# A graph-attention layer: scores by dot products, sums evacuated in halves, a divisor summed by transfers, and a new order of work

### What does this kernel compute?

```python
type_sum = adj @ x
attn_a = sigmoid(concat([type_sum, x], 1) @ Wa.T + ba)
attn_b = sigmoid(concat([type_sum, x], 1) @ Wb.T + bb)
h = x @ W_sa
scores = (h @ a_sa[0, :256])[:, None] + (h @ a_sa[0, 256:])[None, :]
e = where(adj != 0, exp(-leaky_relu(scores, 0.01)), 0.0)
attn = e / (sum(e, axis=1, keepdims=True) + 1e-05)
x_b = adj @ (x @ W_gcnb) + b_gcnb
g = sigmoid(attn_a * (attn @ h) + attn_b * x_b)
out = layernorm(x + g)
```

### What does the change do?

- Scores: x is no longer transposed. The two score vectors are spread over all partitions, and VectorE takes dot products with x, for the gates too. The high part of x moves from GpSimd to ScalarE, and most of the low part to VectorE.
- Order on TensorE: the adjacency sums of pair k + 1 stand before the edge sums of pair k, and transposes go by pairs. The first adjacency piece is loaded in two halves; 20 transposes of a constant run first.
- Divisor: GpSimd issues, for each pair, a transfer that adds its edge weights to one of two buffers, in place of VectorE's additions. A slot of `e_t` is written again only after its transfer has ended.
- Evacuation: the adjacency sums of a chunk are copied out before its last edge sums are done, each half by its own semaphore.
- Bias: VectorE adds it in the first three chunks; a matmul does in the last.
- End: the last chunk has buffers of its own for each block. ScalarE normalises by scale and shift, but for the last block.

The diff follows, cut to its core; most removed lines are left out, as they stand in the kernel above.

```diff
-LOOK = 4
-A_SLOTS = 8
+AHEAD = 2
+WARM_UP = 20
+A_SLOTS = 6
...
+        PROJECT_AT = (0, 2, 4, 5)
         def blocks_at(k):
             c, at = k // CPAIRS - 1, k % CPAIRS
...
+            return (c, PROJECT_AT.index(at)) if 0 <= c < LAST and at in PROJECT_AT else None
...
+        free_raw = [raw[:, (CHUNKS * GROUPS - 5 + i) % RAW_SLOTS, :, :].rearrange("p b m -> p (b m)")
+                    .rearrange("p (i d) -> p i d", d=d) for i in range(2)]
+        def mix_buf(q):
+            return mix[:, q % 2, :] if q < LAST * BLOCKS else free_raw[0][:, q % BLOCKS, :]
+        def y_buf(q):
+            return y[:, q % 2, :] if q < LAST * BLOCKS else free_raw[0][:, BLOCKS + q % BLOCKS, :]
+        def out_buf(q):
+            return y_out[:, q % 2, :] if q < LAST * BLOCKS else free_raw[1][:, q % BLOCKS, :]
+        def adj_t(u):
+            return tp_bank[u // 2 % 2][:, :].bitcast(BF16)[:, u % 2 * ROWS:(u % 2 + 1) * ROWS]
...
+            sp.dma_start(a_row, a_sa[0:1, :]).then_inc(a_loaded, 16)
             sp.dma_start(w_raw[:, TO_H, :, 0:d], w_sa.rearrange("(k p) n -> p k n", p=P)).then_inc(w_sa_loaded, 16)
...
             for g in range(GROUPS):
                 load_x(g)
...
+                if g == 0:
+                    load_first_piece()
+                else:
+                    load_piece(g)
...
+            def spread_a():
+                pe.wait_ge(ones_zeroth, 1)
+                pe.wait_ge(a_loaded, 16)
+                nc.tensor.matmul(acc[E0][:, :], ones_f[0:1, :], a_row, start=True, stop=True).then_inc(a_in_psum, 1)
+            def spread_vecs():
+                pe.wait_ge(vecs_ready, 2 * KH)
+                for side in range(2):
+                    for k in range(KH):
+                        mm = nc.tensor.transpose(post_bank[0][:, side * d + k * P:side * d + (k + 1) * P],
+                                                 vecs[:, k, side:side + 1].to_broadcast([P, P]), ident_f[:, :])
+                mm.then_inc(v_rows_in_psum, 1)
+            def spread_s_left(g):
+                pe.wait_ge(clip_ready[0], g + 1)
+                if g:
+                    pe.wait_ge(w_row_ready, g)
                 for u in range(GROUP):
...
+                    t = g * GROUP + u
                     mm = nc.tensor.transpose(post_bank[1][:, u * P:(u + 1) * P],
...
+                                             s_clip[:, 0, t:t + 1].to_broadcast([P, P]), ident_f[:, :])
                 mm.then_inc(s_row_in_psum, 1)
...
+            def transpose_adj(k):
...
                 tops = words.rearrange("p (b m two) -> p b m two", b=BLOCKS, two=2)[:, :, :, 1]
...
+                for i in range(2):
+                    at = (2 * k + i) % GROUP
+                    for b in range(BLOCKS):
+                        mm = nc.tensor.transpose(adj_t(2 * k + i)[:, b * P:(b + 1) * P],
+                                                 tops[:, b, at * P:(at + 1) * P], ident_b[:, :])
                 mm.then_inc(adjT_in_psum, 1)
...
+                    if h == 0 and t == T - 1:
+                        mm.then_inc(a0_summed, 1)
                 mm.then_inc(a_used, 1)
...
+            def sum_e_high(k):
                 c = k // CPAIRS
                 pe.wait_ge(e_hi_ready, k + 1)
...
+                for h in range(KH):
+                    if k % CPAIRS == 0 and c:
+                        pe.wait_ge(t_lo_ready, 4 * (c - 1) + 3 + h)
+                    for i in range(2):
+                        t = (2 * k + i) % T
                         for part in (HI, LO):
                             nc.tensor.matmul(acc[E0 + h][:, :], x_parts[:, part, t, h * P:(h + 1) * P],
                                              e_hi[:, k % E_PAIRS, i, :], start=(t == 0 and part == HI), stop=False)
+            def sum_e_low(k):
                 pe.wait_ge(e_lo_ready, k + 1)
...
+                for h in range(KH):
+                    for i in range(2):
+                        t = (2 * k + i) % T
                         mm = nc.tensor.matmul(acc[E0 + h][:, :], x_parts[:, HI, t, h * P:(h + 1) * P],
                                               e_lo[:, k % E_PAIRS, i, :], start=False, stop=(t == T - 1))
+                    if h == 0 and k % CPAIRS == CPAIRS - 1:
+                        mm.then_inc(e0_summed, 1)
                 mm.then_inc(e_used, 1)
...
+                if to == TO_G and c == LAST:
+                    mm = nc.tensor.matmul(bank_[:, 0:GC], bias_pick[:, :], bias_rows[:, :], start=False, stop=True)
                 mm.then_inc((proj_a_in_psum, proj_e_in_psum)[to], 1)
...
+            def sum_adj_pair(k):
                 sum_adj(2 * k)
                 sum_adj(2 * k + 1)
...
+            spread_a()
+            pe.wait_ge(ident_ready, 2)
+            for _ in range(WARM_UP):
+                nc.tensor.transpose(post_bank[1][:, 0:P], ident_f[:, :], ident_f[:, :])
+            spread_vecs()
+            transpose_adj(0)
+            transpose_adj(1)
+            spread_s_left(0)
+            sum_adj_pair(0)
+            for k in range(PAIRS - 1):
+                sum_adj_pair(k + 1)
+                if k + AHEAD < PAIRS:
+                    transpose_adj(k + AHEAD)
+                sum_e_high(k)
+                sum_e_low(k)
+                if k in (2, 4, 6):
+                    spread_s_left(k // 2)
+                at = blocks_at(k)
+                if at is not None:
+                    pc, pb = at
                     q = pc * BLOCKS + pb
...
+                    project(pc, pb, TO_G)
                     if pb == 0:
...
                         denominators(pc)
...
                     if q:
                         pe.wait_ge(mix_ready, q)
                     project(pc, pb, TO_H)
             pe.wait_ge(aq_ready, UNITS)
             pe.wait_ge(t_lo_ready, 4 * LAST + 2)
...
+            for b in range(2):
                 project(LAST, b, TO_G)
...
+            sum_e_high(PAIRS - 1)
+            pe.wait_ge(gb_ready, LAST * BLOCKS)
+            pe.wait_ge(z_ready, LAST * BLOCKS)
             denominators(LAST)
+            sum_e_low(PAIRS - 1)
+            for b in range(2, BLOCKS):
+                project(LAST, b, TO_G)
             pe.wait_ge(mix_ready, LAST * BLOCKS)
+            pe.wait_ge(den_step, 3 * LAST + 1)
             pe.wait_ge(t_lo_ready, 4 * LAST + 4)
             for b in range(BLOCKS):
                 project(LAST, b, TO_H)
...
+            def copy_adj(k):
+                act.wait_ge(adjT_in_psum, k + 1)
+                for u in (2 * k, 2 * k + 1):
+                    if u >= A_SLOTS:
+                        act.wait_ge(a_used, u - A_SLOTS + 1)
+                    nc.scalar.activation(a_t[:, u % A_SLOTS, :], adj_t(u), ACT.Copy).then_inc(a_ready, 1)
+            def scale_adj(k):
+                if k < CPAIRS:
+                    act.wait_ge(exps_ready, k // 2 + 1)
+                for u in (2 * k, 2 * k + 1):
+                    if u >= AQ_SLOTS:
+                        act.wait_ge(e_ready, u - AQ_SLOTS + 1)
+                    nc.scalar.activation(aq_t[:, u % AQ_SLOTS, :], adj_t(u), ACT.Copy,
+                                         scale=q_col[:, u % T:u % T + 1]).then_inc(aq_ready, 1)
...
+            def high_x(first, tiles):
+                act.wait_ge(x_loaded[first // GROUP], 16)
+                ts = slice(first, first + tiles)
+                nc.scalar.activation(x_parts[:, HI, ts, :].rearrange("p t d -> p (t d)"),
+                                     x_sb[:, ts, :].rearrange("p t d -> p (t d)"), ACT.Copy).then_inc(x_hi_ready, 1)
...
+            def high_sums(c, first):
+                if c:
+                    act.wait_ge(proj_a_in_psum if first == A0 else proj_e_in_psum, c * BLOCKS)
+                for h in range(KH):
+                    if first == A0:
+                        act.wait_ge((a0_summed, a_used)[h], (c + 1, (c + 1) * T)[h])
+                    else:
+                        act.wait_ge((e0_summed, e_used)[h], (c + 1, (c + 1) * CPAIRS)[h])
+                    nc.scalar.activation(t_hi[:, first + h, :], acc[first + h][:, :], ACT.Copy).then_inc(t_hi_ready, 1)
...
+            def normalise(q):
+                act.wait_ge(shift_ready, q + 1)
+                if 2 <= q < LAST * BLOCKS:
+                    act.wait_ge(out_stored[q % 2], 16 * (q // 2))
+                nc.scalar.activation(out_buf(q), y_buf(q), ACT.Identity, bias=shift[:, q, :],
+                                     scale=rstd[:, q, :]).then_inc(out_ready, 1)
+            high_x(0, 2)
+            high_x(2, 2)
+            copy_adj(0)
+            copy_adj(1)
+            row_of_w(0)
             exps(0)
...
+            scale_adj(0)
+            scale_adj(1)
+            for k in range(PAIRS):
+                c, at = k // CPAIRS, k % CPAIRS
+                mixed = blocks_at(k - AHEAD - 1)
+                if mixed is not None:
+                    gates(*mixed)
+                if c and at == 0:
...
+                    high_sums(c - 1, A0)
+                if k >= 2:
```

(217 more changed lines are left out.)

493 lines of the change are left out of this document (179 added, 314 removed).

### Where does the old version spend its time?

One profiled execution on the slowest core, in us unless ns is written; L12 is line 12 of the kernel. 1 busy time (PEld: TensorE's weight loads), 2 busy tenths in 40 slices (PEclk: granted clock), 3 DMA queues, 4 the chain that ended last, 5 costly groups with the idle time before them and its releaser, 6 DMA issues.

```text
span 259.3 us, 3602 instructions
## 1 busy us (share of the span) xinstructions
PE 220.1 (85%) x1248; PEld 180.1 (69%) x1248; DVE 165.4 (64%) x288; ACT 138.2 (53%) x250; POOL 50.2 (19%) x84
## 2 busy tenths in 40 slices
PE   0669797979996999999979999999799999963910
PEld 0658686767774787878767878787678788853910
DVE  0138156562777764887788777786887778625364
ACT  1164275366567539565766475755865655313230
POOL 2799950000000000111101110101010101101042
PEclk9999989997999999999999999999999999997775
DMA  5999522040314040405140504000000000001001
GB/s 151 377 369 354 187 56 106 4 162 0 96 69 162 0 162 3 162 0 185 26 160 14 170 20 174 11 20 0 1 23 21 0 23 0 20 0 40 4 20 61
DMA packets 15090, 22.13 MB, mean 85 GB/s; under 512 B 2016, under 2 KB 6752, under 8 KB 15072
## 3 DMA queue, kind: packets, MB, share of 16 engines
q1 hardware_dynamic: 13984, 21.89, 24.8%
q10 hardware_dynamic: 1088, 0.00, 0.2%
HBM read 19.80 MB, written 2.10 MB: 84 GB/s over the span
## 4 chain that ended last, share of the span: by engine, by line
PE 70%; issue 9%; ACT 8%; DVE 5%; POOL 3%; DMA 2%; SPq 0%; POOLq 0%; DVEq 0%; ACTq 0%
PE acc L296 23%; PE acc L310 18%; PE acc L316 9%; PE post_bank L335 6%; PE tp_bank L283 5%; ACT aq_t L437 3%; DMA x_sb<-in_x_dram 2%; ACT e_hi L444 2%; DVE den_parts L553 2%; PE post_bank L263 2%; ACT a_t L432 2%; POOL y L716 2%; PE post_bank L252 2%; PE post_bank L270 1%; DVE t_lo L566 1%
## 5 line engine op out<-in xcount | busy, mean ns | idle before, releaser
L530 DVE SCALAR_TENSOR_TENSOR e_t<-w_row,p_col,aq_t 128x512 f32<-128x512 f32 x64 | 49.1, 775 | 42.4 <-ACT aq_t L437 42.3
L296 PE MATMUL acc<-a_t,x_parts 128*128 128x512 f32 x256 | 71.2, 423 | 4.9 <-DVE t_lo L566 4.9
L310 PE MATMUL acc<-e_hi,x_parts 128*128 128x512 f32 x256 | 66.7, 402 | 0.0
L432 ACT ACTIVATE a_t<-tp_bank 128x512 fp32r<-128x512 bf16 x64 | 38.4, 600 | 44.6 <-PE tp_bank L283 44.6
L296 PEld LDWEIGHTS acc<-a_t,x_parts 128*128 128x128 f32 x256 | 48.6, 201 | 15.2 <-issue 3.0
L310 PEld LDWEIGHTS acc<-e_hi,x_parts 128*128 128x128 f32 x256 | 45.9, 189 | 8.5
L437 ACT ACTIVATE aq_t<-tp_bank,q_col 128x512 f32<-128x512 bf16 x64 | 44.1, 689 | 0.0
L538 DVE TENSOR_TENSOR e_lo<-e_t,e_hi 128x1024 fp32r<-128x1024 f32 x32 | 39.9, 1246 | 5.2 <-ACT e_hi L444 5.2
L716 POOL TENSOR_TENSOR y<-x_sb,mix 128x256 f32<-128x256 f32 x16 | 12.3, 766 | 133.5 <-ACT mix L471 133.5
L316 PE MATMUL acc<-e_lo,x_parts 128*128 128x512 f32 x128 | 34.2, 389 | 0.0
L444 ACT ACTIVATE e_hi<-e_t 128x1024 fp32r<-128x1024 f32 x32 | 34.1, 1065 | 0.0
(11 more groups left out here) (79 smaller groups left out, 176.5 us busy)
## 6 DMA issues: line engine op xcount, KB each, us to landing
raw<-in_adj_dram SPq DMA_DIRECT2D x16, 1024.0 KB, 5.2
x_sb<-in_x_dram SPq DMA_DIRECT2D x4, 512.0 KB, 10.7
out_dram<-y_out SPq DMA_DIRECT2D x16, 128.0 KB, 1.7
w_raw<-in_L_gnn_W_sa_dram SPq DMA_DIRECT2D x1, 256.0 KB, 3.0
early<-in_L_gnn_a_sa_dram SPq DMA_DIRECT2D x1, 256.0 KB, 4.7
w_raw<-in_L_gnn_W_gcnb_dram SPq DMA_DIRECT2D x1, 256.0 KB, 11.0
bias_bc<-in_L_gnn_b_gcnb_dram SPq DMA_DIRECT2D x1, 128.0 KB, 8.3
vecs<-in_L_gnn_Wa_dram ACTq DMA_DIRECT2D x1, 1.0 KB, 3.2
```

The lines of the kernel that those rows point to most:

```text
L296: mm = nc.tensor.matmul(acc[A0 + h][:, :], x_parts[:, part, t, h * P:(h + 1) * P], a_t[:, u % A_SLOTS, :], start=(t == 0 and part == HI), ...
L310: nc.tensor.matmul(acc[E0 + h][:, :], x_parts[:, part, t, h * P:(h + 1) * P], e_hi[:, k % E_PAIRS, i, :], start=(t == 0 and part == HI), s ...
L432: nc.scalar.activation(a_t[:, u % A_SLOTS, :], adjT, ACT.Copy).then_inc(a_ready, 1)
L530: nc.vector.scalar_tensor_tensor(out=e_t[:, k % E_PAIRS, i, :], in0=w_row[:, c, :], scalar=p_col[:, u % T:u % T + 1], in1=aq_t[:, u % AQ_S ...
```

### How long did it take before?

| quantity | value |
|---|---|
| time, median of 3 (lowest to highest) | 260.75 us (260.74 to 263.62) |
| the profiled execution's own time | 261.21 us |
| its span | 259.3 us |
| TensorE matmul busy | 220.1 us (85%) |
| VectorE busy | 165.4 us (64%) |
| ScalarE busy | 138.2 us (53%) |
| GpSimd busy | 50.2 us (19%) |

### What was predicted before the run?

The prediction took TensorE to bound the steady part, with large losses at the start, first chunk and end: 260.75 - 9 - 16 - 10 - 3 = 222.75, say 223 us, between 213 and 238.

### What happened to the run time?

Faster: a run takes 15.2% less time than it did.

The changed kernel takes 221.69 us (221.13 to 222.26) where the kernel before took 260.75; the ratio is 0.848, with a 95% interval of 0.842 to 0.854. Its profiled span is 219.7 us, 39.6 us shorter.

What follows compares the result with a forecast made beforehand.

Steps and rivals of the forecast that it cites:

- The start: Up to the first adjacency sum, at 20.04 us before: taking score work off TensorE starts it about 9 us earlier.
- The first chunk: First chunk of rows: score work off TensorE and an earlier adjacency pair save 16 of 22.2 us; dot products fill VectorE.
- The later chunks: Three later chunks: earlier evacuation and fewer bias matmuls save, shared ScalarE and VectorE chain limits it; 1 us each, 3 together.
- The end: After the last sums: early evacuation of adjacency sums, own buffers for last blocks and normalising on ScalarE save about 10 us.
- The strongest way to the other side: Edge weights await accumulating 512 KB transfers: at some 15 us each, 32 pairs take 240, total 265 us; slower given 0.03.

### Why was the prediction right?

The forecast was 223 us (213 to 238), and 221.7 us were measured. The main cause, outright: in the kernel before TensorE spent much of its start, its first chunk and its end on score work and on waits for other engines, and the change takes 36.2 of the 39.6 us of span from there (the end counted with the fourth chunk); the two chunks between give only 3.4 us. For equal work means that what crosses the marks is counted alike: one pair's adjacency sums, 1.9 us, and the projection of a chunk's last block, 1.6 us. The forecast had the stretches and the sizes right; of its reasons some held, some carried less than it thought, and some that carry much are missing from it, so that the sizes are in part luck.

- **The start, forecast 9 us less, measured 8.2.** The first adjacency sum came at 19.8 us before (the forecast read 20.04 off the chain of waits) and at 11.6 after. Before, transposes of x, score matmuls and the scaled copies of the adjacency stood ahead of it; after, the last things ahead of it on TensorE are the transposes of the first piece of adjacency, those of its second half at 10.81 us, and one spread of scores, while the plain copies run beside them. No run took this term alone, nor does one say what loading the piece in halves or the 20 transposes of a constant ahead of it gave.
- **The first chunk, forecast 16 us less, measured 13.9, or 15.8 for equal work.** Its first reason, score work off TensorE, held: transposes, score matmuls and spreads fell from 11.6 to 2.1 us busy in that chunk (3.59 + 5.53 + 2.52 before, 2.06 after), and with 8.6 us of such work added again, read by nothing, the kernel took 6.1 us more. Its second, an adjacency pair issued earlier, gave nothing there: without the pair ahead that chunk took 45.1 us, and 47.5 less the pair's 1.9 is 45.6. What it left out is the divisor. With the additions back on VectorE at the end of its step, in place of the transfers, this chunk took 55.0 us instead of 47.5, VectorE was busy 50.3 of them, and the three later chunks together took no longer. That VectorE would be filled by the dot products was right (41.1 us busy of 47.5); that the transfers make the room for them, worth some 7 us here, the forecast did not count.
- **The later chunks, forecast 1 us each.** The second and third gave 3.4 us together for equal work. The reason given, that new work on the ordered chain of ScalarE and VectorE eats part of the gain, fits a run that lengthened this chain: with the additions for the divisor on VectorE ahead of the gate sums, the kernel took 243.76 us, the later chunks 4.7 to 5.4 us longer each; ScalarE, whose copies of the next adjacency stand behind its wait for the gate sums, waited 33.4 us for these. With the same additions behind the gate sums it took 228.34 us, ScalarE waited 19.8 us (20.1 in the changed kernel), and the later chunks together took no longer than the changed kernel's. The forecast did not see that running a pair's adjacency sums ahead hides the evacuation: without it the kernel took 233.15 us, with 9.8 us of waits at the three boundaries, where the kernel before waited 4.9. The small net is a balance of larger effects that the forecast did not price.
- **The end, forecast 10 us less, measured 12.2 for equal work with the fourth chunk.** The forecast named three parts: copying the adjacency sums out before the last edge sums, own buffers for the last blocks, and normalising on ScalarE. The two parts that runs priced are not among them as such. With the third chunk's last block projected behind the last edge sums, the kernel took 5.1 us more; the early copying hangs on this projection and is undone with it. With the last four blocks in turn again, own buffers kept, it took 2.4 us more. In the kernel before, VectorE stood from 230.7 to 236.3 us in the statistics and normalising of the third chunk's last two blocks, and only then made the low parts that TensorE waited 6.4 us for. Copying the sums out ahead of that work, alone, gave the kernel before only some 2 us, since the last chunk's gate sums still stood behind those blocks. Some 4.7 us of the 12.2 are left that no run took apart (normalising on ScalarE among them).
- **The strongest way to the other side, transfers of 15 us, did not happen:** the adding ones landed in 5.5 us (4.5 to 9.1).

The granted clock bears on the end. After a wait of 6.4 us the kernel before ran the six matmuls of a projection in 1.63 us; with the third chunk's last block late, after 3.1 us of waiting, the mean clock from 206 to 216 us was 0.86; the changed kernel, which waits 0.6 us there, has 1.00 in the 10 us behind the wait and takes 0.71 to 0.95 us for six such matmuls. Granted clocks near 0.5 and 1.00 (0.51 from 237.7 to 243.3 us in the kernel before, 1.00 behind it) are the two levels, 1.2 and 2.4 GHz. The Trainium skill, "TensorE: Matmul & The Clock Gate", Part 1, says that the throttled state is the default and that activity releases it; the traces agree at the end, where the kernel before has 0.50 in its last 9.3 us, without a matmul. At the start they do not show it: there the rows give 1.00 ahead of the first matmul.

A ring, here, is a loop of engines that work in order and wait for one another: VectorE makes the gate sums, ScalarE waits for them ahead of its next adjacency copies, and VectorE needs ScalarE's copies for its next edge weights. The Trainium skill, "TensorE: Matmul & The Clock Gate", "Architectural detail", calls the queues of ScalarE and VectorE "strict FIFO"; the 15.4 us between two places of the same additions agree with it.

### What carries over to other kernels?

Price an addition to an engine stage by stage, and there by what stands behind it in that engine's order; its share of busy time over the whole span does not give the price. With VectorE at 74% busy without them, the same 28 additions, in place of the transfers, cost 22 us ahead of a result that ScalarE waits for and 6.6 us behind it, and those 6.6 us fell in the one chunk in which VectorE was nearly full, busy 50.3 of 55.0 us. Where one engine has all the work, look first for the stretches in which it does not run at its steady rate, the start, the first chunk and the end, and give it independent work across each boundary. When a wait is to be removed, name what stands next behind the same cause: copying out early alone moved the wait of 6.4 us and gained some 2.

### What did the hardware show that was not expected?

- A transfer of 512 KB within SBUF that adds to what is there landed in 5.5 us (median of 24; 4.5 to 9.1), and GpSimd was busy 0.87 us with issuing one. With these and the plain copies, 16.8 MB in all, the 1,024 KB loads landed in 11.1 us instead of 5.1 without them; TensorE did not wait for it. The Trainium skill, "DMA: Bandwidth & Descriptors", section "SWDGE vs HWDGE vs iDMA", says that adding in a transfer is for GpSimd's queue alone; here they ran there, with the plain copies 4,608 packets of the software queue.
- Small float32 matmuls are dear: 24 of them with four columns each, 48 instructions in the trace, took TensorE 5.5 us, 0.23 us each, as much as one of the adjacency sums' 512-column matmuls on float32r in a row of eight (1.90 us).
